# Row normalisation on ScalarE, and the range tables behind the groups of the first stage

**Trace summary.** One profiled execution on the slowest core, in us unless ns is written; L12 is line 12 of the kernel. 1 busy time (PEld: TensorE's weight loads), 2 busy tenths in 40 slices (PEclk: granted clock), 3 DMA queues, 4 the chain that ended last, 5 costly groups with the idle time before them and its releaser, 6 DMA issues. The chain is left out here.

```text
span 1386.4 us, 19322 instructions
## 1 busy us (share of the span) xinstructions
PE 1158.4 (84%) x7143; PEld 773.9 (56%) x7143; DVE 811.5 (59%) x1473; ACT 636.4 (46%) x754; POOL 191.0 (14%) x185
## 2 busy tenths in 40 slices
PE   3895667778888888888899399999999279999996
PEld 1562334445555555555566245555555268888885
DVE  6884988878877766776766434334332843333332
ACT  0231888777776666766655044444543001111110
POOL 2356010000000000000000000000000044444421
PEclk8897899999999999999999699999999689999998
DMA  6123477645664443543342436555332156555520
GB/s 227 47 91 104 153 240 212 159 129 138 149 132 109 109 109 69 109 97 85 83 87 46 156 122 212 185 210 197 118 132 116 46 219 217 182 183 166 183 88 13
DMA packets 255114, 188.09 MB, mean 136 GB/s; under 512 B 154147, under 2 KB 238372, under 8 KB 254896
## 3 DMA queue, kind: packets, MB, share of 16 engines
q1 hardware_dynamic: 191600, 100.36, 26.6%
q0 software_dynamic: 11984, 46.72, 9.8%
q10 hardware_dynamic: 51440, 39.79, 8.7%
HBM read 65.61 MB, written 85.20 MB: 109 GB/s over the span
## 5 line engine op out<-in xcount | busy, mean ns | idle before, releaser
L725 ACT CAST counts<-win_ps 128x980 f16<-128x980 f32 (+1 forms) x311 | 285.8, 978 | 151.0 <-PE win_ps L806 150.8
L806 PE MATMUL win_ps<-col_hot,src_hot 128*128 128x245 f16 x1258 | 185.5, 280 | 58.2 <-ACT counts L725 45.1
L1479 PE MATMUL down<-wd,HT 128*128 x896 | 203.2, 380 | 0.0
L1318 PE MATMUL r_up<-r_xT,w 128*128 128x512 f32 x416 | 196.9, 598 | 0.3 <-ACT r_work L1269 0.3
L619 DVE TENSOR_TENSOR col_hot<-cols,codes 128x1960 f16<-128x1960 f16 x164 | 192.0, 1171 | 0.0
L806 PEld LDWEIGHTS win_ps<-col_hot,src_hot 128*128 128x128 f16 x1258 | 115.7, 100 | 128.7 <-issue 32.7
L1479 PEld LDWEIGHTS down<-wd,HT 128*128 128x128 f32 x896 | 166.6, 191 | 20.5
L815 PE MATMUL dst_ps<-counts,v1p 128*128 128x384 f16 (+1 forms) x914 | 159.8, 316 | 0.6 <-DVE counts L634 0.6
L739 ACT COPY turned_back<-win_ps 128x1536 f16<-128x1536 f16 (+3 forms) x108 | 137.6, 1274 | 33.5 <-PE win_ps L830 26.5
L1456 ACT COPY HT<-e_tps 128x512 f32<-128x512 f32 x56 | 32.8, 587 | 254.5 <-PE e_tps L1467 254.5
L852 PE MATMUL src_ps<-turned_back,v1p 128*128 128x512 f16 (+3 forms) x600 | 140.6, 369 | 0.5 <-DVE sumT L643 0.5
(11 more groups left out here) (192 smaller groups left out, 1185.9 us busy)
## 6 DMA issues: line engine op xcount, KB each, us to landing
rows<-r_work SPq DMA_DIRECT2D x26, 1024.0 KB, 4.0
wd<-in_Wd SPq DMA_DIRECT2D x8, 1024.0 KB, 7.3
X<-in_x SPq DMA_DIRECT2D x13, 512.0 KB, 8.0
residual<-X SPq DMA_DIRECT2D x13, 512.0 KB, 2.8
r_work<-residual SPq DMA_DIRECT2D x13, 512.0 KB, 5.1
rows<-r_work SPq DMA_DIRECT2D x13, 512.0 KB, 3.4
kept<-counts ACTq DMA_DIRECT2D x1, 4416.0 KB, 13.7
kept<-counts ACTq DMA_DIRECT2D x1, 4128.0 KB, 13.7
```

The source lines that it names most:

```text
L725: last = nc.scalar.copy(counts[:, band % 2, :, at:at + full * WIN].rearrange("p h (w r) -> p h w r", r=WIN), win_ps[:, n % 2, 0:full, 0:WC ...
L806: last = nc.tensor.matmul(win_ps[:, n % 2, w, 0:WCOL], src_hot[:, b % HOTS, pair, :, half], col_hot[:, b % HOTS, pair, :, half], start=Tru ...
L1318: last = nc.tensor.matmul(up[:, j % 2, :], w1[:, k, j * P:(j + 1) * P], xT[:, k, :], start=(k == 0), stop=(k == K1 - 1))
L1479: last = nc.tensor.matmul(down[:, n % 3, 0:D], HT[:, n % 3, j, :], wd[:, j, ds(e * D, D)], start=(j == 0), stop=(j == KH - 1))
```

**Starting point.**

| what | us |
|---|---|
| median of the runs | 1390.24 |
| the profiled execution: its own time | 1388.18 |
| its span | 1386.4 |
| TensorE, VectorE, ScalarE busy over the span | 1158.4 (84%), 811.5 (59%), 636.4 (46%) |
| TensorE busy from 24.30 to 42.50 us | 7.24 of 18.20, granted clock 0.59 |
| end of the last instruction of the first stage on GpSimd | 121.65 |
| last table load of ScalarE in the first stage (line 448, at 7.57) | 1.28 |

**Reference program.**

```python
def _layernorm(x, axis=-1, eps=1e-05):
    m = jnp.mean(x, axis=axis, keepdims=True)
    v = jnp.var(x, axis=axis, keepdims=True)
    return (x - m) / jnp.sqrt(v + eps)
...
verts_w0 = verts @ w0_w.T + w0_b          # verts = _layernorm(x), 6250 x 256
verts_w1 = verts @ w1_w.T + w1_b
neighbor_sums = segment_sum(verts_w1[src], dst)
x = x + verts_w0 + pad(neighbor_sums)
x = x + ffn(_layernorm(x))                # 8 experts, the best one per node
```

**Change tried.** ScalarE forms the normalised rows, as x times rstd plus a shift per row (minus mean times rstd); VectorE computes the shift. On VectorE the weights are scaled first, the highest nodes are then spread, and group 1 is normalised at once. Window ranges, the read and scan of the row, the eleven counts and two conversions go one by one behind the groups. On TensorE the sums for the weight scale come first, the table sum last ahead of the products, and the wait on `rows_read` is gone.

```diff
+        shift = sb("shift", [P, GT], f32)
...
                 own.done(nc.vector.reciprocal(rstd[:, :], rstd[:, :]))
                 own.wait()
-                if g:
-                    dve.wait_ge(tps_ok, g)
-                for u in range(GT):
-                    last = nc.vector.tensor_scalar(XN[:, u, :], X[:, g * GT + u, :],
-                                                   moments[:, u, 0:1], rstd[:, u:u + 1], ALU.subtract, ALU.mult)
-                last.then_inc(xn_ok, 1)
+                nc.vector.scalar_tensor_tensor(shift[:, :], moments[:, :, 0], -1.0, rstd[:, :], ALU.mult, ALU.mult).then_inc(scale_ok, 1)
...
+            def highest_nodes():
+
+                dve.wait_ge(rows_ok, 1)
+                ready(nc.vector.tensor_copy(wide.rearrange("p (h n) -> p h n", h=2), tab_ps[:, :, 0:CHUNKS_PAD // 2]))
+                ready(nc.vector.tensor_tensor_scan(highs, wide[:, 0:CHUNKS], wide[:, 0:CHUNKS], 0.0, ALU.max, ALU.max))
+
+            def first_chunks(q):
+
+                ready(nc.vector.tensor_scalar(counted, highs, first[:, q:q + 1], 0.0, ALU.is_lt, ALU.add,
+                                              accum_out=low[:, q:q + 1]))
...
             normalise(0)
+            scale_weights()
             dve.wait_ge(edges_in, 16)
...
             spread_rows(nc, wide.rearrange("p (c e) -> p c e", e=P), ends, ident_f, ALU).then_inc(wide_ok, 1)
-            scale_weights()
...
-            dve.sem_inc(rows_read, 1)
-            for q in range(WIN_TILES):
-                ready(nc.vector.tensor_scalar(counted, highs, first[:, q:q + 1], 0.0, ALU.is_lt, ALU.add,
-                                              accum_out=low[:, q:q + 1]))
...
             normalise(1)
...
             for g in range(GROUPS):
                 finish(g, 0)
                 if g + 2 < GROUPS:
                     normalise(g + 2)
                 finish(g, 1)
+                if g == 0:
+                    window_ranges()
+                if g == 1:
+                    highest_nodes()
+                if 2 <= g < 2 + WIN_TILES:
+                    first_chunks(g - 2)
+                if g == 3:
+                    nc.vector.tensor_copy(edges["lanes1"][:, :, :].rearrange("p l w -> p (l w)"), iota_l)
+                if g == 4:
+                    nc.vector.tensor_copy(edges["cols"][:, :, :].rearrange("p l w -> p (l w)"), iota_c)
+            nc.vector.tensor_copy(low_i[:, :], low[:, :])
+            nc.vector.tensor_copy(edges["low0_i"][:, :], low[:, :])
...
+            def centred(g):
+                act.wait_ge(scale_ok, g + 1)
+                if g:
+                    act.wait_ge(tps_ok, g)
+                for u in range(GT):
+                    last = nc.scalar.activation(XN[:, u, :], X[:, g * GT + u, :], ACT.Identity,
+                                                bias=shift[:, u:u + 1], scale=rstd[:, u:u + 1])
+                last.then_inc(xn_ok, 1)
+
             root(0)
+            centred(0)
             turned_copy(0)
             root(1)
+            centred(1)
             turned_copy(1)
             for g in range(GROUPS):
                 if g + 2 < GROUPS:
                     root(g + 2)
+                    centred(g + 2)
                 high_part(g)
...
             pe.wait_ge(consts, 3)
+            pe.wait_ge(size_ok, 1)
+            for k in range(2):
+                last = nc.tensor.matmul(sps[:, 0:DN], ones[:, :], size[:, k, :], start=(k == 0), stop=(k == 1))
+            last.then_inc(size_sum, 1)
             turn(0)
+            pe.wait_ge(w_ok, 1)
+            nc.tensor.matmul(sps[:, DN:DN + 1], bound[:, :], ident_f[:, 0:1], start=True, stop=True).then_inc(unscale_sum, 1)
             pe.wait_ge(wide_ok, 1)
...
             last.then_inc(rows_ok, 1)
-            pe.wait_ge(size_ok, 1)
-            for k in range(2):
-                last = nc.tensor.matmul(sps[:, 0:DN], ones[:, :], size[:, k, :], start=(k == 0), stop=(k == 1))
-            last.then_inc(size_sum, 1)
-            pe.wait_ge(w_ok, 1)
-            nc.tensor.matmul(sps[:, DN:DN + 1], bound[:, :], ident_f[:, 0:1], start=True, stop=True).then_inc(unscale_sum, 1)
-            pe.wait_ge(rows_read, 1)
             pe.wait_ge(unscale_read, 1)
```

More of the change, by code:

```diff
@@ L281, in prepare @@
         edges_in, iotas, zero_sums, setup_own = sem("edges_in"), sem("iotas"), sem("zero_sums"), sem("setup_own")
-        wide_ok, rows_ok, rows_read = sem("wide_ok"), sem("rows_ok"), sem("rows_read")
+        wide_ok, rows_ok = sem("wide_ok"), sem("rows_ok")
         unscale_read = sem("unscale_read")
         x_in, w_in = [sem(f"x_in{g}") for g in range(GROUPS)], sem("w_in")
-        consts, stats_ok, sqrt_ok = sem("consts"), sem("stats_ok"), sem("sqrt_ok")
+        consts, stats_ok, sqrt_ok, scale_ok = sem("consts"), sem("stats_ok"), sem("sqrt_ok"), sem("scale_ok")
         stat_own = sem("stat_own")
@@ L402, in ready, with window_ranges @@
                 chain.wait()
+            def window_ranges():
+                dve.wait_ge(iotas, 3)
+                ready(nc.vector.tensor_single_scalar(win_b, win_a, 4, ALU.arith_shift_right))
+                ready(nc.vector.tensor_single_scalar(win_b, win_b, 205, ALU.mult))
+                ready(nc.vector.tensor_single_scalar(win_b, win_b, 10, ALU.arith_shift_right))
+                ready(nc.vector.scalar_tensor_tensor(in_band, win_b, -float(WIN_BAND), win_a, ALU.mult, ALU.add))
+                ready(nc.vector.tensor_scalar(first[:, :], win_b, float(BN), None, ALU.mult))
+                ready(nc.vector.scalar_tensor_tensor(first[:, :], in_band, float(WIN), first[:, :], ALU.mult, ALU.add))
+                ready(nc.vector.tensor_scalar(width[:, :], in_band, -float(WIN), float(BN), ALU.mult, ALU.add))
+                ready(nc.vector.tensor_scalar(width[:, :], width[:, :], float(WIN), 0.0, ALU.min, ALU.max))
+            def highest_nodes():
[5 more added lines that the diff above has]
+                                              accum_out=low[:, q:q + 1]))
             normalise(0)
+            scale_weights()
             dve.wait_ge(edges_in, 16)
@@ L408, in _ @@
             spread_rows(nc, wide.rearrange("p (c e) -> p c e", e=P), ends, ident_f, ALU).then_inc(wide_ok, 1)
-            scale_weights()
[L410 to L424, removed]
-            dve.sem_inc(rows_read, 1)
-            for q in range(WIN_TILES):
-                ready(nc.vector.tensor_scalar(counted, highs, first[:, q:q + 1], 0.0, ALU.is_lt, ALU.add,
-                                              accum_out=low[:, q:q + 1]))
-            nc.vector.tensor_copy(low_i[:, :], low[:, :])
-            nc.vector.tensor_copy(edges["low0_i"][:, :], low[:, :])
             normalise(1)
-            nc.vector.tensor_copy(edges["lanes1"][:, :, :].rearrange("p l w -> p (l w)"), iota_l)
-            nc.vector.tensor_copy(edges["cols"][:, :, :].rearrange("p l w -> p (l w)"), iota_c)
             for g in range(GROUPS):
```

**After the run.** The edit saved 0.87% of the run time.

| | before | after |
|---|---|---|
| median of the timed runs, us | 1390.24 (1389.19 to 1393.24, 5 runs) | 1378.11 (1376.13 to 1381.94, 5 runs) |
| the profiled execution, us | 1388.18 | 1376.76 |
| its span, us | 1386.4 | 1374.7 |
| group 1 is turned by TensorE at, us | 40.75 | 22.37 |
| last product of the first stage ends at, us | 117.40 | 103.83 |

The ratio of after to before is 0.9913, 95% interval 0.9892 to 0.9934: faster by 12 us. The forecast was 1375.5 us in a range of 1371 to 1380.

A forecast was written before the change was run, and what follows sets the result against it. The prediction took TensorE to bound the first stage, with the winnable time in its early waits: 1390.2 - 16.2 (group 1 turned earlier) + 1.5 (moved work given back) = 1375.5 us, range 1371 to 1380.

The forecast's parts named there:

- taking the normalising off VectorE buys nothing in the steady part: First stage, steady part: TensorE is busy for all of 12.07 us, so relieving VectorE of 1.4 us gains nothing there.
- The starting gain: Start of the first stage: group 1 turned at about 24.5 us instead of 40.75, 16.2 us gained.
- The start of the first product: TensorE, first stage: table sum done by 19.7 us on a shorter chain, where the product had started at 24.36.
- the length of that product: TensorE's first product, ahead of group 1's turn: taken as 5.49 us at half clock, as before.
- The giving back: First stage, moved work now between groups: 1.5 us lost in all, window ranges behind group 0 included.
- the copy and the scan beyond VectorE's slack: Behind group 1: conversion and scan (1.1 and 1.89 us) exceed VectorE's slack by about 2 us; TensorE loses about 1.2.
- Four Identities: ScalarE, forming a group's rows: 256 columns cost about 0.42 us each, extrapolated from copies, four 1.7 us.
- The rival of table loads: ScalarE, each group: two loads of 1.28 us, period 7.2 us, ending near 1392 us; no chance of its own given.
- The stages behind it were forecast unchanged: Stages after the first: shift unchanged, give or take a few microseconds of clock.

**Why the prediction was right, and where its terms were off.**

**The main cause.** The change is worth about 12 us (ratio 0.9913, interval 0.9892 to 0.9934), all of it won in the first stage. Before, TensorE waited 4.88 us for the window ranges and for the highest-node row to be read and scanned, and 10.90 us more for group 1's rows, which stood on VectorE behind eleven counts of 1.1 us. After, group 1 is turned at 22.37 us instead of 40.75: the first product starts 4.57 us earlier, the wait of 10.90 us behind it is gone, and it is itself 2.75 us shorter. At the last product 13.57 us are left. The prediction named this path and both waits.

**Both halves of the change are needed.** The prediction said that taking the normalising off VectorE buys nothing in the steady part by itself, and gave VectorE some 5.6 us per group with a count, within TensorE's period of 6.04 (measured: busy 19.93 us in four periods, 4.98 each); with the 1.4 us of normalising it would not have fitted. With the new order alone (rows formed by VectorE) the kernel took 1386.26 us against 1391.11 before: VectorE's period became 6.67 us. With the move to ScalarE alone, in the old order, it took 1395.16 us, slower than the 1391.11 before. With both, but the eleven counts in one block behind group 2, it took 1388.16 us against 1391.88 before, with TensorE idle for 8.50 us there. So the gain is the early group 1, kept only because the displaced work fits, piece by piece, into slack that the move to ScalarE made.

**The starting gain was undersized: 16.2 us said, 18.38 measured.** The start of the first product was forecast at 19.7 us and came at 19.79. The term that missed is the length of that product. It was taken as 5.49 us, as in the profile before, where TensorE had been idle for 4.88 us ahead of it and the granted clock was 0.50 (1.2 GHz). With the table sum directly in front of it, it took 2.74 us at a granted clock of 1.00 (2.4 GHz). That is one execution: in four more profiles of kernels that are the same up to there it took 3.06 to 4.12 us, and in the slowest of them its weight loads up to 22.31 us came 0.64 us apart, the pace that they had before at 0.50. So the term missed by 2.75 us in this profile and by 1.4 to 2.4 in the four others, and what sets the moment at which the clock rises stays open.

**The giving back was undersized: 1.5 us said, 4.81 measured** (18.38 at the turn of group 1, 13.57 at the last product). And the 4.81 are a net. At 6.04 us a period all the way, the stretch from the turn of group 1 to the last product would take some 75.2 us. After the change it takes 81.46, so 6.3 us are lost to the moved work. Before, it took 76.65, because behind the 10.90 us of idle time the turn and product of group 1 were slow themselves (timeline of TensorE before):

```profile
42.51 5.91 PE L489 MATMUL vps<-W,xT 128*128 128x384 f32 x16
48.26 1.04 PE L479 MATMUL tps<-ident_f,XN 128*128 128x128 f32 x8
```

That group took 7.51 us (40.75 to 48.26) at a granted clock of 0.80: its turn 1.97 us where later ones take 1.04, its product 5.91 where later ones take 5.33. These 1.5 us the change won back too, and the forecast had no term for them. It had one of 1.5 us for the moved work, where 6.3 were lost. The forecast priced the moved VectorE operations at their durations from before. There they ran while GpSimd was idle; behind the groups they run beside GpSimd's residual addition, and stand still until it ends. Two of the window-range operations, of 11 columns, took 2.23 and 1.08 us instead of 0.16 and 0.17, the scan 2.82 instead of 1.89, two conversions 1.23 and 1.36 instead of 0.28 and 0.41: 5.8 us together. With GpSimd's additions held back until that work was done, and nothing else changed, the durations returned to the old ones, TensorE's waits between the groups fell from 4.95 to 1.34 us, and the stretch from the turn of group 1 to the last product from 81.46 to 76.80 us (in a second pair of profiles from 81.47 to 76.79). That is 1.6 us above the 75.2, about the 1.5 of the forecast. The last product ended 4.03 us earlier. The kernel took 1376.36 us against 1379.51 of the kernel after beside it, where the intervals of the two ratios to before overlap. The 1.34 us that stay are the copy and the scan beyond VectorE's slack, foreseen as 1.2.

The Trainium skill has a rule for this in "SBUF — State Buffer", section "Who interferes with whom": the port pair that VectorE and GpSimd share is an exclusive lock, taken by VectorE's fast two-port forms and, on the reading side against a GpSimd operation that reads SBUF, by an instruction with two SBUF inputs; whichever comes second "fully blocks". The trace agrees with it: the first integer operation ends with the addition (29.19 against 29.16 us) and the conversions 0.15 and 0.26 us behind it, the scan with its two SBUF inputs held a GpSimd operation for 1.6 us in turn (2.74 against 1.15), and the copy out of PSUM (1.08) and the counts with an accumulator (1.07, beside an addition at 44 us) were untouched.

**Four Identities were taken as 1.7 us and take 2.08.** The extrapolation from ScalarE's copies of 512 and 1024 columns (0.62 and 1.01 us) left out that an Identity reads a scale and a bias per row, which the copies don't; no run varied that alone. One Identity of 256 columns took 590 ns. It did no harm in the steady part, where TensorE is busy for all of 24.14 us in four periods, but it lies on the path of every turn that waits for rows.

The Trainium skill, "ScalarE: Activation LUTs", section "What ACT_TABLE_LOAD costs", gives an ACTIVATE as 186 ns plus 0.833 ns per column plus about 93 ns for each operand held per partition. For 256 columns and two such operands that is 585 ns as an estimate, and the trace has 590.

**The rival of table loads did not come.** It held that root and Identity might need different tables and pay two loads of 1.28 us in each group. The trace after has a single table load in the first stage, of 1.28 us ahead of the first root; root, Identity and copies share it. The rival was also priced low: the forecast counted 5.4 us from the end of a half's product to the rows, and with two loads in that path the period would be about 8.0 us, not 7.2. The Trainium skill says in "ScalarE: Activation LUTs", section "Table sets: the hidden batching unit", that identity is in every set; the trace agrees.

**Size and remainder.** The net in the first stage was 13.57 us against 14.7 forecast: two misses of opposite sign, +2.2 and -3.3. The mechanism was right, but that these two cancelled to 1.1 us was luck: the first product alone varies by 1.4 us between profiles. The stages behind it were forecast unchanged, and in the profiled execution they were 1.9 us longer (1259.5 against 1257.6), which gives the 11.7 us of the spans. This remainder varies: 1257.6 us before, 1259.5 and 1261.5 in two profiles of the kernel after, 1263.2 and 1262.3 in two profiles with the additions held. The three other kernels, whose first stage ended later than after the change, had 1259.9 (new order, rows formed by VectorE), 1258.9 (old order, rows formed by ScalarE) and 1261.5 (counts in one block). In the profile with 1263.2 us, a stretch of 20 us of the graph stage, which begins 80 us behind the stage's first VectorE operation, had a granted clock of 0.76; the same stretch after the change had 0.91. The windows of the kernel with the additions held (length, busy us of PE, PEld, DVE, ACT, POOL, granted clock, DMA share, GB/s):

```profile
191.30:211.30 20.00, 15.97 (x93) 9.51 (x94) 15.82 (x20) 14.54 (x17) 0.00 (x0) 0.76 0.55 149
```

And of the kernel after the change:

```profile
195.19:215.19 20.00, 15.02 (x102) 8.89 (x100) 16.44 (x21) 15.27 (x19) 0.00 (x0) 0.91 0.71 166
```

In the other pair of profiles it is the other way round in the same stretch: 0.91 with the additions held and 0.85 after the change. So the granted clock of this stretch changes between executions of one kernel (0.91 and 0.85, 0.76 and 0.91), and the low one does not belong to the additions being held. Whether the clock accounts for the 2 to 6 us, and whether an earlier end of the first stage tends to lengthen the rest, wasn't isolated and stays open.

**What to carry to other kernels.**

Look for the wait that ends on a serial piece of work which the next step doesn't need, and move that work into the slack of later periods, in pieces no larger than the slack: eleven counts spread out cost nothing in the steady periods, while all in one block they cost the kernel about 9 us (1388.16 against 1379.51). Ask which engine must first be relieved to have that slack; taking work off an engine that isn't the bound brings nothing by itself, and here was slower. Before pricing a moved VectorE operation by its old duration, look at what GpSimd does at its new place.

**What the runs showed of the hardware that was not expected.**

- A VectorE operation of 11 int32 columns, 0.16 us by itself, took 2.23 us beside a GpSimd addition of 128x1024 and ended within 0.03 us of it; a conversion of 256 columns, 0.28 us by itself, took 2.34 us in the kernel with the counts in one block. Both began within 0.2 us of the addition's start, which takes 2.36 us: the price was what was left of GpSimd's operation, whatever the size of VectorE's.
- The first product took 5.49 us at a granted clock of 0.50 after a wait of 4.88 us. When the table sum ran directly ahead of it, it took 2.74 and 2.75 us at 1.00 in two profiles and 3.06 to 4.12 in four others. Eight such instructions took 4.68 us at 0.58 behind 8.50 us of idle time (counts in one block), and 4.51 us at 0.61 behind only 2.09 us (rows formed by VectorE in the new order). Behind 0.73 us in the kernel after and 1.88 us in the kernel with rows formed by VectorE they took 2.82. Where an idle wait of TensorE was followed by a lower clock, it cost 1.5 to 2.7 us beyond its own length.
